# A residual GNN kernel on one core: a third dense layer in high and low parts, late pairs moved to the fifth sparse layer, GIN rows worked in place

**Profiler page.** The page is one execution under the profiler, slowest core; times in us unless marked ns, Lnnn a source line. Parts: engine busy times, 40 slices in busy tenths (PEclk is TensorE's granted clock), DMA queues, the critical chain, the costliest instruction groups (busy, mean ns, idle before and its releaser), DMA issues.

```text
span 3346.3 us, 39739 instructions
## 1 busy us (share of the span) xinstructions
PE 2928.8 (88%) x11833; PEld 1909.7 (57%) x11833; DVE 2061.3 (62%) x6028; ACT 1873.9 (56%) x3321; POOL 1402.2 (42%) x1315
## 2 busy tenths in 40 slices
PE   7999999949989999999999999998776998887663
PEld 4556666635656655567767767774443554444332
DVE  3897777736767753266656656647776666665543
ACT  4656666625656667676767767764443654443222
POOL 0003777777760000054344434424323553443776
PEclk9999999979999999999999999998888999998766
DMA  2222222225451246666656747654444875665332
GB/s 64 90 88 79 65 64 77 55 75 155 148 157 55 70 159 234 215 207 209 200 178 216 230 147 232 220 185 148 154 137 131 243 239 165 190 197 170 101 101 71
DMA packets 448371, 495.19 MB, mean 148 GB/s; under 512 B 45856, under 2 KB 352115, under 8 KB 448154
## 3 DMA queue, kind: packets, MB, share of 16 engines
q1 hardware_dynamic: 400156, 400.50, 36.9%
q0 software_dynamic: 48000, 92.14, 10.3%
HBM read 250.25 MB, written 242.43 MB: 147 GB/s over the span
## 4 chain that ended last, share of the span: by engine, by line
PE 49%; POOL 20%; DVE 11%; issue 10%; DMA 5%; ACT 5%; SPq 1%; POOLq 0%; DVEq 0%; ACTq 0%
PE mm L910 17%; PE pc L910 12%; PE pd L910 7%; POOL new_rows L777 6%; POOL of_dst L777 3%; POOL node_tab L782 3%; POOL of_src L777 3%; POOL got L777 2%; POOL out_x L782 2%; PE pa L1077 2%; PE pa L1075 2%; PE pb L900 2%; DVE agg L1528 2%; PE pb L905 2%; PE pa L905 2%
## 5 line engine op out<-in xcount | busy, mean ns | idle before, releaser
L777 POOL DMA_INDIRECT got<-h_tab,h_idx x400 | 429.8, 1074 | 1074.1 <-DMA h_tab<-new_rows 563.0
L1131 ACT ACTIVATE h_t<-mm,b_s 128x512 f32<-128x512 f32 x784 | 494.9, 688 | 140.7 <-PE mm L910 140.2
L910 PE MATMUL mm<-h_t,w_s 128*128 128x512 f32 x1176 | 540.4, 598 | 0.3 <-ACT h_t L1131 0.3
L1484 DVE TENSOR_TENSOR low<-h_t,high 128x1024 fp32r<-128x1024 f32 x196 | 238.3, 1216 | 316.0 <-ACT h_t L1131 315.9
L1129 ACT ACTIVATE high<-mm,b_s 128x512 fp32r<-128x512 f32 x392 | 247.4, 683 | 218.6 <-PE mm L910 218.6
L910 PE MATMUL mm<-high,w_hi 128*128 128x512 f32 (+1 forms) x784 | 346.4, 442 | 5.4 <-ACT h_t L1131 5.4
L910 PEld LDWEIGHTS mm<-h_t,w_s 128*128 128x128 f32 x1176 | 218.2, 193 | 228.0 <-issue 224.0
L777 POOL DMA_INDIRECT got<-g_tab,g_idx x200 | 212.0, 1060 | 232.2 <-DMA g_tab<-new_rows 97.1
L910 PE MATMUL mm<-high,w_lo 128*128 128x512 f32 (+1 forms) x784 | 308.6, 394 | 0.0
L1528 DVE TENSOR_TENSOR_SCAN agg<-keep,agg,pa 128x512 f32<-128x512 bf16 x125 | 159.6, 1277 | 131.6 <-PE pb L900 130.9
L782 POOL DMA_INDIRECT node_tab<-scatter_val,scatter_idx x100 | 109.4, 1094 | 309.2 <-DVE src_idx L1388 279.0
(11 more groups left out here) (229 smaller groups left out, 6758.2 us busy)
## 6 DMA issues: line engine op xcount, KB each, us to landing
state_x<-new SPq DMA_DIRECT2D x100, 512.0 KB, 2.9
h_tab<-new_rows SPq DMA_DIRECT2D x100, 512.0 KB, 4.0
state<-state_x SPq DMA_DIRECT2D x100, 512.0 KB, 4.4
g_tab<-new_rows SPq DMA_DIRECT2D x100, 256.0 KB, 4.3
x_t<-in_x_turned SPq DMA_DIRECT2D x97, 256.0 KB, 4.6
y_tab<-z_rows SPq DMA_DIRECT2D x97, 256.0 KB, 2.4
new<-y_tab SPq DMA_DIRECT2D x62, 256.0 KB, 3.3
out_x<-got SPq DMA_DIRECT2D x62, 256.0 KB, 3.8
```

What stands on the lines that cost most here:

```text
L777: pool.indirect_dma_start(out=to, out_offset=None, in_=table, in_offset=bass.IndirectOffsetOnAxis(ap=index, axis=0)).then_inc(done, 16)
L910: last = pe.matmul(to[:, 0:cols], w, m, start=begin and i == 0, stop=end and i == len(weights) - 1)
L1131: last = act.activation(h_t[q][:, i, 0:c], mm[q][i][:, 0:c], ACT.Tanh, bias=bias[:, i:i + 1])
L1484: dve.tensor_tensor(out=low[q][:, :, 0:c], in0=h_t[q][:, :, 0:c], in1=high[q][:, :, 0:c].bitcast(f32), op=ALU.subtract).then_inc(h_low, 1)
```

**Starting point.**

| what | before |
|---|---|
| median of 3 runs | 3355.43 us (3352.14 to 3362.44) |
| the profiled execution, its own time / span | 3348.27 / 3346.3 us |
| TensorE busy | 2928.8 us (88%) |
| VectorE / ScalarE / GpSimd busy | 2061.3 (62%) / 1873.9 (56%) / 1402.2 us (42%) |
| TensorE in 40 slices, tenths | `7999999949989999999999999998776998887663` |
| GpSimd in 40 slices, tenths | `0003777777760000054344434424323553443776` |
| granted TensorE clock, tenths | `9999999979999999999999999998888999998766` |
| tanh of 128x512 to `high` (L1129) | x392, 683 ns each |
| `low` = `h_t` - `high` (L1484), 128x1024 | x196, 1216 ns each |
| chain that ended last | TensorE 49%, GpSimd 20%, VectorE 11%, issue 10%, DMA 5%, ScalarE 5% |

**Reference program.**

```python
def cheb(h, W, b):
    agg = segment_sum((h * dinv[:, None])[src], dst)
    return concatenate([h, -(agg * dinv[:, None])]) @ W + b
h = tanh(cheb(x, W1, b1))              # 128 -> 256
for _ in range(3):
    h = tanh(cheb(h, W2, b2))          # 256 -> 256
x = layernorm(x + cheb(h, W3, b3))     # 256 -> 128
g = x
for i in range(3):                     # GIN, 128 -> 128
    msg = relu(g[src] + edge_attr @ Wl[i] + bl[i])
    g = leaky((g + segment_sum(msg, dst)) @ W[i] + b[i])
out = layernorm(x + g)
```

**Change tried.**

1. Layer two of the dense pairs (`l == 1`) joins the split layers, so that layers two to four are split.
2. The preparation of indices by column starts at pair 6 instead of 8; rows of x are gathered every 3.5 slots of the plan instead of 3, and stored 12 slots later instead of 5.
3. z of the dense pairs is transposed into `pa` and `pb` in turn, where both blocks went to `pa`.
4. Dense pairs 34 to 48 are spread over L1 to L4; late pairs are spread over L5, G1 and G2, and G3 runs alone. Late pairs have four buffers for their rows and are loaded two pairs ahead.
5. The gin chain is computed in one tile `y_t`, without `u_t` and `g_t`, and the norm is computed in the tile that held y.
6. The residuals of L5 and G3 are no longer stored transposed in `res_x` and added before the transpose back; their rows are loaded from `src_dst_x` or `y_tab` and added after it. The norms of L5 and G3 are made by pairs of blocks, in steps placed between other work.

```diff
-DENSE_SPLIT = (2, 3)
+DENSE_SPLIT = (1, 2, 3)
-PREP_COLUMNS, PREP_X = 8, 20
+PREP_COLUMNS, PREP_X = 6, 20
-CHEB_SLOTS, CHEB_GAP = {L1: 0.5, L2: 0.5, L3: 0.5, L4: 0.5, L5: 0.5}, 0.8
-GIN_SLOTS, GIN_GAP = {G1: 1.0, G2: 1.0, G3: 1.0}, 1.0
+SLOTS = {L1: 0.5, L2: 0.5, L3: 0.5, L4: 0.5, L5: 0.8, G1: 1.0, G2: 1.0, G3: 0.0}
+GAP = {L1: 0.8, L2: 0.8, L3: 0.8, L4: 0.8, L5: 1.0, G1: 1.2, G2: 1.2, G3: 1.2}
...
-        prep.setdefault(divmod(10 * PREP_X + 3 * b, 10), []).append(("gather_x", b))
-        prep.setdefault(divmod(10 * PREP_X + 3 * b + 5, 10), []).append(("store_x", b))
+        prep.setdefault(divmod(10 * PREP_X + 7 * b // 2, 10), []).append(("gather_x", b))
+        prep.setdefault(divmod(10 * PREP_X + 7 * b // 2 + 12, 10), []).append(("store_x", b))
...
-    plan += spread(sparse_parts(range(G1), chebyshev_steps, CHEB_SLOTS, CHEB_GAP), slots)
+    plan += spread(sparse_parts(HIDDEN), slots)
...
-    slots = [(gin_slot(k, at, EARLY, last), []) for k in range(EARLY, PAIRS) for at in range(10)]
-    parts = list(sparse_parts(GIN, gin_steps, GIN_SLOTS, GIN_GAP))
-    before_scatter = len(parts) * 2 // 3
-    plan += spread(parts[:before_scatter], slots + [([("norm2", last)], [])])
+    slots = [(gin_slot(k, at), []) for k in range(EARLY, PAIRS) for at in range(10)]
+    parts = list(sparse_parts((L5, *GIN)))
+    alone = [i for i, (part, _) in enumerate(parts) if any(p[0] == "norm_slots" and p[1] == G3 for p in part)][0]
+    plan += spread(parts[:alone], slots)
...
-        z_bank = lambda k, q: pa if k < FIRST - 1 else mm[q][1]
+        z_bank = lambda k, q: mm[q][1] if k >= FIRST - 1 else pb if q and k > PREP_COLUMNS else pa
...
-                wait(pe, z_evac, 2 * k + q)
+                wait(pe, z_evac, 2 * k + q if k <= PREP_COLUMNS + 1 else 2 * k - 1 + q)
...
-                    wait(act, g_ready, 6 * k + 2 * (g - 1) + q + 1 if g else 6 * (k - 1) + 4 + q + 1)
-                    act.activation(u_t[q][:, 0:c], bank[:, 0:c], ACT.Identity,
-                                   bias=bg_s[:, g:g + 1]).then_inc(u_ready, 1)
+                    act.wait_ge(g_mm, 6 * k + 2 * (sub - 1) + q + 1)
+                    act.activation(y_t[q][:, 0:c], bank[:, 0:c], ACT.Identity,
+                                   bias=bg_s[:, sub - 1:sub]).then_inc(u_ready, 1)
...
-                    sp.dma_start(res[q][:, :], res_x[int(ph == G3), b]).then_inc(res_in[q], 16)
...
+                    of = (slot_rows(b, src_dst_x, 0)[:, :, D:2 * D] if ph == L5 else slot_rows(b, y_tab, N))
+                    sp.dma_start(res_rows[q], of).then_inc(res_in[q], 16)
...
+                    dve.tensor_tensor(out=normed[b % 4], in0=pd[:, :].rearrange("p (j f) -> p j f", f=D),
+                                      in1=res_rows[q], op=ALU.add).then_inc(row_halves, 1)
```

More of the change, by code:

```diff
@@ L87, in dense_turn, with gin_slot @@
     return []
-def gin_slot(k, at, first, last):
+def gin_slot(k, at):
     out = [("gin", k, at // 2, at % 2)]
-    if k > first and at == 0:
+    if at == 9 and k + 1 in (EARLY, PAIRS):
+        out.append(("norm2", k))
+    if k not in (0, EARLY) and at == 0:
         out.append(("norm2", k - 1))
-    if at == 6 and k < last:
+    if k < EARLY - 1 and at == 8:
         out.append(("load_y", k + 1))
+    if EARLY <= k < PAIRS - 2 and at == 2:
+        out.append(("load_y", k + 2))
     return out
@@ L102, in chebyshev_steps, with sparse_parts @@
     for s in range(-3, BLOCKS + 2):
-        yield [("mm", ph, s - 1, 0), ("new", ph, s - 1, 0), ("in", ph, s), ("store_res", ph, s), ("scale", ph, s + 1),
-               ("gather", ph, s + 3), ("agg_split", ph, s)]
+        products = [("mm", ph, s - 1, 0), ("new", ph, s - 1, 0)]
+        sums = [("in", ph, s)]
+        yield [*(sums + products if ph == L5 else products + sums), ("load_late", ph, s + 1), ("load_res", ph, s - 1),
+               ("scale", ph, s + 1), ("gather", ph, s + 3), ("agg_split", ph, s)]
         yield [("mm", ph, s - 1, 1), ("new", ph, s - 1, 1), ("back", ph, s - 2), ("rows", ph, s - 2),
-               ("state_split", ph, s + 1), ("store_state", ph, s - 1), ("store_rows", ph, s - 2),
-               ("load", ph, s + 3), ("load_late", ph, s + 1)]
+               ("norm_slots", ph, s - 2), ("state_split", ph, s + 1), ("load", ph, s + 3), ("store_state", ph, s - 1),
+               ("store_rows", ph, s - 2)]
 def gin_steps(ph):
     for s in range(-4, BLOCKS + 2):
-        yield [("in", ph, s), ("store_res", ph, s), ("gather", ph, s + 4), ("load", ph, s + 2)]
+        yield [("in", ph, s), ("gather", ph, s + 4), ("load", ph, s + 2), ("load_res", ph, s - 1)]
         yield [("mm", ph, s - 1, 0), ("new", ph, s - 1, 0), ("load_late", ph, s + 1), ("store_state", ph, s - 1)]
-        yield [("back", ph, s - 2), ("rows", ph, s - 2), ("store_rows", ph, s - 2), ("scatter", ph, s - 2)]
-def sparse_parts(phases, steps, slots, gap):
+        yield [("back", ph, s - 2), ("rows", ph, s - 2), ("norm_slots", ph, s - 2), ("store_rows", ph, s - 2)]
+def sparse_parts(phases):
     for ph in phases:
-        for part in steps(ph):
+        for part in (gin_steps if ph in GIN else chebyshev_steps)(ph):
             inside = part[0][2] in range(BLOCKS)
-            yield [p for p in part if 0 <= p[2] < BLOCKS], slots[ph] if inside else gap
+            yield [p for p in part if 0 <= p[2] < BLOCKS], (SLOTS if inside else GAP)[ph]
 def spread(parts, slots):
@@ L150, in put, with begin @@
         del steps[what][:count]
+    def begin(what, at):
+        put(what, None)
+        if what != "norm_slots":
+            steps[what] = [(what, *at, i) for i in range(NORM_STEPS + 2)]
+            steps[what].append(("store_y" if what == "norm1" else "store_out", *at))
+            return
+        ph, b = at
+        if ph not in NORMED or b % 2 == 0 and b + 1 < BLOCKS:
+            return
+        steps[what] = [(what, ph, b // 2, i) for i in range(NORM_STEPS + 1)]
+        for r in range(b - b % 2, b + 1):
+            steps[what] += [("scale_rows", ph, r), ("store_scaled", ph, r)]
     for piece in plan:
         what, *at = piece
+        if what in ("turn_z", "load_y") or (what == "gather" and at[0] == G1):
+            put("norm1", None)
+        if what == "load_y" or (what == "norm_slots" and at[0] == G3):
+            put("norm2", None)
+        if what == "gather" and at[0] == G1:
+            put("norm_slots", None)
         if what in steps:
-            put(what, None)
-            steps[what] = [(what, *at, i) for i in range(NORM_STEPS + 2)] + [(stored[what], *at)]
+            begin(what, at)
             continue
[L158 to L161, removed]
         out.append(piece)
@@ L493, in halves_after, with normed_stored, y_place, all_out_stored @@
             return 2 * min(n + 1, hidden) + max(0, n + 1 - hidden)
+        def normed_stored(eng):
+            for i in range(4):
+                eng.wait_ge(normed_out[i], 16 * len(range(i, BLOCKS, 4)))
+        def y_place(k):
+            return (k % 2, k - 2) if k < EARLY else (k % 4, k - 4 if k >= EARLY + 4 else
+                                                     max([j for j in range(EARLY) if j % 2 == k % 4], default=None))
+        Y_AT, loads = {}, [0] * 4
+        for k in range(PAIRS):
+            loads[y_place(k)[0]] += 16
+            Y_AT[k] = loads[y_place(k)[0]]
+        def all_out_stored(eng):
+            for q in range(2):
+                for v in range(2):
+                    eng.wait_ge(out_stored[q][v], 16 * len(range(v, PAIRS, 2)))
         def if_unsorted(eng):
@@ L643, in load_y @@
             def load_y(k):
+                at, last = y_place(k)
                 for q, tiles, rows in dense_blocks(k):
                     sp.wait_ge(y_stored[q], 16 * (k + 1))
-                    if k >= EARLY:
+                    if last is None:
                         sp.wait_ge(z_ready, 2 * PAIRS)
-                    wait(sp, z2_ready, 2 * (k - 2) + q + 1)
-                    sp.dma_start(y_in(k, q)[:rows, :tiles, :],
-                                 dense_view(y_tab, k, q, tiles, rows)).then_inc(y_loaded[q][k % 2], 16)
+                    elif last >= 0:
+                        sp.wait_ge(out_stored[q][last % 2], 16 * (last // 2 + 1))
+                    sp.dma_start(y_in[q][at][:rows, :tiles, :],
+                                 dense_view(y_tab, k, q, tiles, rows)).then_inc(y_loaded[q][at], 16)
             def store_out(k):
@@ L912, in product @@
                 return last
+            begun = {"dense": 0, "gin": 0}
             def dense(k, l, q):
@@ L1071, in come_in @@
                             pe.wait_ge(z_evac, 2 * PAIRS)
+                        wait(pe, chain_copied, b)
                         wait(pe, chain_made, b - 1)
@@ L1157, in come_in @@
                     act.wait_ge(turned, n + 1)
-                    wait(act, res_out[q], before(RES_OUT_AT, n))
                     wait(act, mm_done, 2 * (n - 1))
@@ L1209, in new_block @@
```

(85 more changed lines are left out.)

313 lines of the change are left out of this document (105 added, 208 removed).

**Predicted.** The prediction took TensorE to bound the kernel up to the last sparse layer, and GpSimd's gathers and scatters the last. It summed 3355 - 58 - 50 - 40 = 3207 us, 8 times in 10 between 3150 and 3280.

**Effect.** The kernel now needs 4.0% less time.

The changed kernel takes 3224.78 us (3221.73 to 3226.74, 4 runs) where the kernel before takes 3357.56: a ratio of 0.9604, 95% interval 0.9586 to 0.9622, 133 us faster. Its profiled execution has a span of 3224.9 us.

What follows compares the result with a forecast made beforehand.

Steps and rivals of the forecast that it cites:

- First term: Dense pairs, layer two: short products take 2.79 us per block instead of 3.44, 64 us over 98 blocks, about 58 left.
- what is added lies beside this ... which both have room for: Added tanh (133 us of ScalarE) and subtractions (119 us of VectorE) run beside TensorE's work; only 6 us surfaces.
- Second term: Before transposes of z: earlier column work, later stores of x rows and two z banks give 50 us back.
- Third term: Late stages: late pairs in layer five, loads two pairs ahead and dense pairs over four layers remove some 40 us idle.
- The last layer: The last layer, like the tail, stays bound by GpSimd's gathers and scatters; nothing is gained there.
- The way to a slower end: In-order queues, ScalarE's tanh: TensorE waits 1.5 us more at 98 blocks, sparse layers idle 25 us more; about 3380 us.

**Why the total held and its largest term did not.**

**The total.** 3207 us was forecast, 3224.8 measured, within 3150 to 3280. That it held so well is luck, because errors cancelled: the sum was 58 us for splitting layer two, 50 for the wait before z and 40 for the late stages, and the runs give -19 + 49 + 102 = 132 us, each good to some 5 us.

**The main cause.** Most of the measured 133 us comes from the rewritten late half, behind the start of pair 33: with layer two back in float32 and the old preparation of indices put back, the kernel took 3254.5 us against 3356.7 before, 102 us less. The new preparation is worth 49 us more (3254.5 to 3205.7 us). These sizes are shown by runs; what inside the late half does it is read from traces, and the single shares stay open. Two things stand out there. In the second GIN layer, which is 51 us shorter with the pairs in their old places, an in-order queue no longer stands in front of work that could go: SyncE's wait for the load of the next state, now placed one block ahead and not two, fell from 124.4 to 24.3 us (18.9 with the pairs in their old places), and TensorE's wait for the rows of y behind that load from 23.4 us to none. In layer five, which is 48 us shorter in that kernel, TensorE's wait for the state fell from 20.6 us to none, and that for the sums of edges from 32.7 to 16.3 us, where VectorE no longer works 4 us at one go on the norm of a block; against that TensorE waits there 10.5 us for scaled rows, and 0.7 before. In the changed kernel, whose late pairs stand in layer five, these are 12.1 and 26.2 us.

**First term, splitting layer two, 58 us faster: wrong, and it was the failed step.** The price of the products was right (3.44 to 2.85 us a block), but the step "what is added lies beside this ... which both have room for" judged ScalarE and VectorE by their mean load. With layer two back in float32 the changed kernel took 3205.7 us, so the split costs 19 us. Its gain went to waits. From pair 13 to 21 a pair's period fell only from 31.9 to 31.3 us where 1.2 us were saved, for TensorE then waited 0.6 us per pair for a tile of y; over the whole kernel that wait is 43.2 us with the split and 4.9 without. With these tiles loaded a slot earlier it fell to 29.5 us, and the kernel took 3212.6 us, 12 us less. In the hidden sparse layers 14.4 of the 16.5 us of TensorE's work that the split saves came back as idle time. And with the split 300 indirect transfers of GpSimd took 452 us and not 421, on whose end the gathers of x rows wait; SyncE then stood 171.8 us and not 131.5 for these rows between pairs 21 and 33, where 11 of the 22 us stand by which its trace is longer. Another 9 stand ahead of pair 7, half of them waits for tiles of y; the rest of these stays open. Put alone into the kernel before, the split lengthened the longest wait from 42.7 to 83.8 us and cost 76 us. It shortened work on an engine while the next thing that engine needed came from a chain of others (VectorE, GpSimd, SyncE) that it slowed. That it is the added subtractions that slow GpSimd was not isolated.

**Second term, the wait before z, 50 us: right in size, and in cause but for one part.** With the old preparation put back beside layer two in float32 the kernel is 49 us slower. The second bank for z, which the forecast listed among the cures, is none: with both banks and the old preparation a wait of 43.2 us in one piece stood there, as with one bank before (42.7). The net 49 us hold a loss that was not forecast: the runs of the edge index, crowded into fewer slots, take about 180 us as before, one pair fewer gets done beside them, and pair 7 starts 28 us later. Between pairs 21 and 33 the new preparation then gains 79 us. That the size came out at 50 is in part luck.

**Third term, the late stages, 40 us: right in sign, mis-sized, and by another way.** It measured 102 us. The forecast put it down to late pairs in layer five, loads two pairs ahead and dense pairs moved off layer five. With the pairs in their old places the kernel lost 10 us, with loads one pair ahead nothing. Two things were overlooked. The late rows came late because of what stood before them in SyncE's queue, as the trace of the second GIN layer shows. And as idle time went, busy time shrank as well. The stretch behind pair 33 before, and in the changed kernel with layer two in float32:

```profile
1153.90:3346.00 2192.10, 1870.83 (x7943) 1237.10 (x7941) 1261.38 (x3156) 1209.47 (x2214) 864.23 (x800) 0.92 0.56 179
```

```profile
1111.00:3203.00 2092.00, 1823.62 (x7943) 1215.61 (x7941) 1221.69 (x3000) 1225.85 (x2239) 854.73 (x800) 0.94 0.59 182
```

With the same 7943 TensorE instructions, busy time fell from 1870.8 to 1823.6 us while idle time fell from 321 to 268 us. The granted clock rose with it, from 0.92 to 0.94 of 2.4 GHz: in the second GIN layer from 0.91 to 0.98, in layer five from 0.88 to 0.92. The Trainium skill, TensorE: Matmul & The Clock Gate, section "What's actually happening", describes two clocks of 1.2 and 2.4 GHz, the higher one granted when TensorE has been busy; the rows agree in direction, since in the kernel before the clock is lowest (0.69, in the third GIN layer) where TensorE is idle most (120 of 286 us).

**The last layer.** Nothing to be gained there was right: the third GIN layer takes 286 us before and 288 us after, with GpSimd's gathers and scatters as its longest work (207 and 205 us).

**The way to a slower end.** The forecast named in-order queues that make TensorE wait 1.5 us at each of 98 blocks, 147 us. Such a wait came, but by another path, through tiles of y and rows of x rather than through ScalarE's tanh, and half as large: the split's gain of 58 us and 19 us more.

**What to carry to other kernels.**

Before you price work on the busiest engine, walk the in-order queue of the engine that issues its transfers: an entry that waits for something not yet due holds all that stands behind it. Here the parts of the change that rearranged such work gave 102 and 49 us, and the part that saved arithmetic on the busiest engine cost 19. A faster product pays only where the engine's next input is there; ask what the added work on its neighbours does to the slowest chain, here one through GpSimd and SyncE. And when a change has several parts, undo them one by one even if the total is good: one of these cost 19 us of the 151 that the others gave.

**What the runs showed of the hardware.**

- The same 300 indirect transfers of GpSimd took 418 to 421 us in the three kernels with four `low` subtractions of 1.22 us per pair on VectorE, and 446 to 457 us in the eight kernels with six (and with four more tanh of 0.69 us on ScalarE).
- A drop of TensorE's idle time by 53 us came with 47 us less busy time for the same number of instructions of the same shapes, at a granted clock of 0.94 and not 0.92.
